# Maxima and sums turned by VectorE instead of TensorE, and GpSimd's additions split by head, in a two-layer attention kernel

## The chip, the core and the metric

The kernel runs on one core of a Trainium2 chip. The metric is the device time of one execution in microseconds (us). The engines of the core work in parallel and wait for each other by semaphores: TensorE (PE; its weight loads are listed as PEld), VectorE (DVE), ScalarE (ACT), GpSimd (POOL) and SyncE (SP), which issues nearly all DMAs here.

## What is computed

Two layers, each of a cross attention over a memory and a feed-forward part, on x of 8 batches x 512 rows x 512 columns:

```
x = x + tanh(g_xattn[0]) * attention(ctx, layernorm(x))      16 heads of 32, mask by length, bias b
x = x + tanh(g_ffn[0])   * tanh(layernorm(x) @ w @ w1 @ w2 + bias)
x = x + tanh(g_xattn[1]) * attention(ctx, layernorm(x))       8 heads of 64, mask by key
x = x + tanh(g_ffn[1])   * quantised_gated_ffn(layernorm(x))
attention = softmax(q k^T / sqrt(d) + bias + mask) v, its keys and values cut from ctx
```

The first three lines, with the last layernorm, are the first part of the kernel; the quantised gated feed-forward is the second part, which the change does not touch.

## The kernel before

**Phases, groups, slots.** The first part runs 16 phases, one for each layer and batch, in the order (0,0), (0,1), (1,0), (0,2), (1,1), (0,3) and so on to (1,7). A phase has 4 groups of 128 columns: 4 heads in layer 0, 2 heads in layer 1 (each as two stacks of 32 rows, so two matmuls per score). `Plan` writes the order of all engines' work by hand, in slots: a phase has 16 slots, one for each group `g` and key or query tile `j`. In slot s+4g+j TensorE makes the scores of 128 queries for each head ("S", line 373) and VectorE takes their row maxima (L602). Six slots later (`LAG_B`) the turned scores ("ST", L389: keys on partitions) are made with the maxima subtracted inside the matmul, ScalarE takes exponentials (L510), and one slot later TensorE multiplies by the values ("PV", L405). `GAPS` puts extra slots ahead of phase 2 and of the last phase, whose queries depend on the phase two before.

**The maxima's way.** After a group's last maximum VectorE splits the maxima into a high and a low part (`split_max`, L612, L614, in `mx`). TensorE turns them by four transposes ("maxT", L419) in slot s+4g+4, ScalarE copies the result to `rows` (L529), and SP sends it by one DMA per head into rows 96 and 97 of the stack `qs` (`max_to_rows`, L872); the first ST of the group waits for that.

**The sums' way.** GpSimd adds the exponentials of two key tiles for two heads at once (`add`, L731, into `acc`). In slot s+4g+11 TensorE adds over the partitions with a block of ones ("sums", L426: 8 matmuls of 512 columns in layer 0, 4 in layer 1, each recorded twice), ScalarE copies the sums (L535), in the next slot TensorE turns them ("sumT", four transposes, L463) and then the values ("back", L471). VectorE makes the reciprocals (L627 and L629, or L631), multiplies them by the gate (L635) and scales the values (L644).

**PSUM rings.** S, sumT and back share a ring of three banks which VectorE empties (`d_bank`, semaphores d_full and d_free). ST and the other jobs (maxT, sums, the query turns "qT" L433, "fT", "f") share a ring of two pairs of banks which ScalarE empties (a_full, a_free). All engines take their work in the written order, SP too.

**The chains.** Between them run the chains that make the next queries: SP loads x, VectorE takes statistics (L661, L663), GpSimd the root (L741 to L746), ScalarE normalises (L563), TensorE turns (qT), ScalarE copies twice into `cq` (L539, L540), GpSimd subtracts (L756), SP stores (`q_store`, L853) and later reads back (`q_rows`, L866, L867). The next query's copy into `cq` waits until the store has landed. Layer 0 has the feed-forward between (L438, L445, L670).

Of the kernel before, what the change touches and what calls it, by code (L numbers as in the profile page):

```python
# [21 lines left out]
F32 = mybir.dt.float32  # L22
# [11 lines left out]
P = 128  # L34
# [20 lines left out]
GAPS = 14, 14  # L55
# [22 lines left out]
class Plan:  # L78


    def __init__(self):
# [3 lines left out]
        for ph in range(NP):  # L85
            s = BASE[ph]
            for g in range(G):
# [4 lines left out]
                self.x[s + 4 * g + 4, 0] = "maxT", ph, g  # L92
                self.put(self.sp_end, s + 4 * g + 4, "max_rows", ph, g)
                end = s + 4 * g + LAG_B + 5
                self.x[end, 1] = "sums", ph, g
                self.put(self.d, end + 1, "sumT", ph, g)
                self.put(self.d, end + 1, "back", ph, g)
# [46 lines left out]
    def chains(self, ph):  # L144
        layer, b = PHASES[ph]
        s = BASE[ph]
        if not layer:
# [10 lines left out]
            for t in range(T):  # L158
                self.put(self.sp, at + 2 * t - 3 if b else FIRST_SLOT, "x_load", "q0", b, t)
                done = self.query(at + (2 if b else 1) * t, ph, t, "q0")  # L160
# [5 lines left out]
        end = s + 4 * (G - 1) + LAG_B + 7 + 4 * (ph == 1)  # L166
# [23 lines left out]
    def number(self):  # L190
# [4 lines left out]
        for s in self.slots:  # L195
            for what in self.pe_steps(s):
                (d if what[0] in ("S", "sumT", "back") else v if what[0] == "PV" else a).append(what)
# [36 lines left out]
def phase1(nc, sb, sem, dram, gates, psum, ident):  # L234
# [11 lines left out]
    sums = sb("sums", [P, S], F32)  # L246
    nmax = sb("nmax", [P, 2, 16], F32)
    mx = sb("mx", [P, 7 * T + P], F32R)
# [54 lines left out]
    def group(ph, g):  # L303
        return G * ph + g
# [54 lines left out]
    def pe_program(pe):  # L359
        def scores(ph, g, j, h):  # L360
# [9 lines left out]
            for i, k in enumerate(parts):  # L370
                last = i == len(parts) - 1
                K = ROWS_BIAS if last else ROWS_QK
                done = nc.tensor.matmul(d_bank(n), qs[0:K, g, k, P * j:P * j + P], kT[0:K, b % 2, 4 * g + k, :],  # L373
# [35 lines left out]
        def x_job(what):  # L409
# [5 lines left out]
            if kind == "maxT":  # L415
                g = what[2]
                pe.wait_ge(m_step, 2 * group(ph, g) + 2)
                for j in range(T):
                    done = nc.tensor.transpose(x_bank[:, P * j:P * j + P], mx[:, 8 * j:8 * j + P].bitcast(F32), ident[:, :])  # L419
            elif kind == "sums":  # L420
                g, hs = what[2], heads_of(ph)
                pe.wait_ge(acc_step, plan.ADD["add", ph, g, 1, hs // 2 - 1] + 1)
                for k in (0, 1):
                    for h in range(hs):
                        c = h if hs == 4 else 2 * k + h
                        done = nc.tensor.matmul(x_bank[32 * c:32 * c + 32, :], ones[:, :], acc[:, k, h, :],  # L426
                                                start=(hs == 2 or k == 0), stop=(hs == 2 or k == 1))
            elif kind == "qT":
# [29 lines left out]
        def sums_back(ph, g):  # L458
            n = plan.D["sumT", ph, g]
# [1321 lines left out]
```

## Time and profile before

| what | value |
|---|---|
| time, median of 3 runs | 2413.77 us (2411.94 to 2414.85) |
| the profiled execution | 2409.46 us, its span 2407.7 us |
| mean granted TensorE clock | 0.945 of full speed |
| busy share: PE, PEld, DVE, ACT, POOL | 86%, 56%, 60%, 52%, 41% |
| first part of the kernel | 0 to about 1450 us of the span |
| one phase of layer 0 and one of layer 1 together | about 162 us |

Busy shares are of the span. Starts in the views are in us from the span's start. In the views that group instructions, the numbers after the bar are busy us in total and mean ns of one, then the idle time of that engine just before them.

### The profile page before, as it was taken

To read this page: it belongs to the slowest core of one execution; us is meant where nothing else is said; L and a number is where in the kernel's file an instruction comes from. 1 tells how busy PE (TensorE), PEld (TensorE's weight loads), DVE (VectorE), ACT (ScalarE), POOL (GpSimd) and SP (SyncE) were. 2 spreads that over 40 slices of the span, in tenths; PEclk is the share of its full clock that TensorE was granted. 3 is DMA by queue.
4 is the path that set the end of the run, shared out by engine and by line. 5 is a ranking of instruction groups with operands and counts; after the bars stand their busy time and mean duration, and the time that the engine had idled before them with its cause. 6 is when DMAs were issued, how large, how long until landed. Compare 5 with 4: busy or idle time off the path is not lost. (4 is left out here: it accounts for less than half of the span.)

```text
span 2407.7 us, 28397 instructions
## 1 busy us (share of the span) xinstructions
PE 2070.9 (86%) x9663; PEld 1342.0 (56%) x9663; DVE 1434.2 (60%) x2184; ACT 1241.8 (52%) x1435; POOL 980.1 (41%) x1002
## 2 busy tenths in 40 slices
PE   2799699998999999989999676999999999049999
PEld 1554354544544544445445335788888777038887
DVE  3456247647556566575564438677656689975554
ACT  2355445646546456456465232222257756975554
POOL 3256545746738557467375343111113357000000
PEclk9999899999999999999999887999999999569999
DMA  7763358656755765665541515557459846945442
GB/s 193 199 136 73 101 142 172 155 139 162 172 142 132 174 155 154 141 174 144 148 120 41 152 35 202 201 193 257 154 192 320 299 152 246 339 155 166 159 151 84
DMA packets 239028, 398.79 MB, mean 166 GB/s; under 512 B 20458, under 2 KB 108666, under 8 KB 238108
## 3 DMA queue, kind: packets, MB, share of 16 engines
q1 hardware_dynamic: 238308, 395.92, 57.1%
q8 instruction: 78, 1.28, 0.2%
q10 hardware_dynamic: 576, 1.05, 0.1%
q14 instruction: 66, 0.54, 0.1%
HBM read 242.92 MB, written 153.21 MB: 165 GB/s over the span
## 5 line engine op out<-in xcount | busy, mean ns | idle before, releaser
L602 DVE TENSOR_REDUCE nmax<-psum 128x1 f32<-128x512 f32 x768 | 500.8, 685 | 390.1 <-PE psum L373 388.3
L731 POOL TENSOR_TENSOR acc<-p 128x1024 f32<-128x1024 f32 x192 | 455.4, 2382 | 235.7 <-PE psum L426 130.0
L510 ACT ACTIVATE p<-psum,key_bias 128x1024 f32<-128x1024 f32 x384 | 414.5, 1112 | 176.1 <-PE psum L389 161.1
L373 PE MATMUL psum<-kT,qs 102*128 102x512 f32 (+1 forms) x1024 | 393.2, 448 | 76.7 <-DVE nmax L602 42.9
L389 PE MATMUL psum<-qs,kT 98*128 98x512 f32 (+1 forms) x1024 | 315.6, 410 | 43.2 <-ACT cq L540 25.5
L373 PEld LDWEIGHTS psum<-kT,qs 102*128 102x128 f32 (+1 forms) x1024 | 193.5, 199 | 235.3 <-DVE nmax L602 129.6
L405 PE MATMUL psum<-p,v 128*32 128x512 f32 (+1 forms) x1536 | 283.7, 626 | 0.4 <-ACT p L510 0.4
L1331 PE MATMUL psum<-x_hl,gate_hl 128*128 128x512 f32 x1152 | 273.6, 396 | 4.9 <-issue 4.9
L1378 PE MATMUL psum<-w_hl,o_hl 128*128 128x512 f32 x1152 | 263.6, 391 | 4.8 <-issue 4.8
L1331 PE MATMUL psum<-x_hl,w_hl 128*128 128x512 f32 x1152 | 265.1, 392 | 1.2 <-ACT ev L1403 1.2
L389 PEld LDWEIGHTS psum<-qs,kT 98*128 98x128 f32 (+1 forms) x1024 | 190.8, 194 | 109.8 <-ACT cq L540 32.9
L1378 PEld LDWEIGHTS psum<-w_hl,o_hl 128*128 128x128 f32 x1152 | 217.8, 189 | 50.3 <-issue 4.9
L1331 PEld LDWEIGHTS psum<-x_hl,gate_hl 128*128 128x128 f32 x1152 | 217.0, 191 | 49.5 <-issue 5.3
L1331 PEld LDWEIGHTS psum<-x_hl,w_hl 128*128 128x128 f32 x1152 | 217.5, 189 | 47.0 <-ACT ev L1403 1.6
L1403 ACT ACTIVATE ev<-psum 128x1024 f32<-128x1024 f32 x96 | 97.9, 1021 | 269.9 <-PE psum L1331 254.4
L1684 POOL TENSOR_SCALAR sig<-work 128x1024 uint16<-128x1024 f32 x96 | 128.3, 1345 | 185.6 <-ACT work L1423 168.8
L563 ACT ACTIVATE xn<-x,rstd 128x512 f32<-128x512 f32 x128 | 102.4, 809 | 104.7 <-POOL rstd L746 93.2
L1644 DVE TENSOR_TENSOR o_hl<-uq,o_hl 128x1024 fp32r<-128x1024 int16 x48 | 58.8, 1225 | 128.0 <-ACT o_hl L1485 128.0
L445 PE MATMUL psum<-w_ffn,xnT 128*128 128x512 f32 x256 | 123.3, 626 | 0.0
L756 POOL TENSOR_TENSOR cq<-cq 128x512 fp32r<-128x512 f32 x61 | 77.9, 1278 | 91.8 <-ACT cq L540 91.7
L1423 ACT ACTIVATE work<-gate_q,numbers 128x1024 f32<-128x1024 int16 x96 | 106.7, 1143 | 12.7 <-POOL sig L1684 12.6
L1524 DVE TENSOR_REDUCE cols<-ev 128x1 f32<-128x1024 f32 x48 | 58.4, 1217 | 85.6 <-ACT ev L1403 85.5
(137 smaller groups left out, 2470.8 us busy)
## 6 DMA issues: line engine op xcount, KB each, us to landing
qs<-q_parts SPq DMA_DIRECT2D x192, 256.0 KB
raw_up<-up SPq DMA_DIRECT2D x90, 512.0 KB, 4.5
q_parts<-cq SPq DMA_DIRECT2D x122, 256.0 KB, 3.1
kT<-k_parts SPq DMA_DIRECT2D x96, 256.0 KB
gate<-ev SPq DMA_DIRECT2D x48, 512.0 KB, 3.3
work<-gate SPq DMA_DIRECT2D x48, 512.0 KB, 6.0
up<-ev SPq DMA_DIRECT2D x48, 512.0 KB, 3.2
x<-in_x SPq DMA_DIRECT2D x64, 256.0 KB, 5.3
```

The source lines that it names most:

```text
L373: done = nc.tensor.matmul(d_bank(n), qs[0:K, g, k, P * j:P * j + P], kT[0:K, b % 2, 4 * g + k, :], start=(i == 0), stop=last)
L389: done = nc.tensor.matmul(pair(n)[:, i, :], kT[0:K, b % 2, 4 * g + k, P * kc:P * kc + P], qs[0:K, g, k, :], start=(m == 0), stop=last)
L405: done = nc.tensor.matmul(o_bank[w * h:w * h + w, :], v[:, b % 2, kc, P * g + w * h:P * g + w * h + w], p[:, n % P_RING, h, :], start=(kc ...
L445: done = nc.tensor.matmul(x_bank, xnT[:, c, :], w_ffn[:, c, :], start=False, stop=(c == C - 1))
L510: nc.scalar.activation(p[:, m % P_RING, 2 * pr:2 * pr + 2, :], pair(n), ACT.Exp, bias=key_bias[:, layer, b, kc:kc + 1]).then_inc(a_free, 1)
L563: nc.scalar.activation(xn_tile(n), x_tile(x_key(kind, ph, t)), ACT.Identity, bias=rstd[:, n % 4, 2:3], scale=rstd[:, n % 4, 1:2]).then_inc ...
L602: nc.vector.tensor_reduce(nmax[:, group(ph, g) % 2, col:col + 1], d_bank(n), AX.X, ALU.max).then_inc(d_free, 1)
L731: nc.gpsimd.tensor_tensor(acc[:, k, hs, :], p[:, m % P_RING, hs, :], p[:, (m + 1) % P_RING, hs, :], ALU.add).then_inc(acc_step, 1)
L1331: last = nc.tensor.matmul(place[:, half, :], weights[:, 2 * s + half, a, c, :], x_hl[:, par, b, c, :], start=(t == 0), stop=(t == len(term ...
L1378: last = nc.tensor.matmul(psum[:, 4 * (b % 2) + j, :], o_hl[:, z % 2, a, 512 * i + P * j:512 * i + P * j + P], down_hl[:, 2 * s + i, b_, : ...
L1423: nc.scalar.activation(sigmoid_place(q), gate_q[:, m, :], ACT.Sigmoid, scale=sc["gate_scale"][:, 0:1]).then_inc(sigmoid_done, 1)
L1684: nc.gpsimd.tensor_scalar(sig[:, q % SIGS, :], sigmoid_place(q), SIG, 1.0, ALU.mult, ALU.mult).then_inc(sig_done, 1)
```

## The change

The maxima: `mx` becomes four blocks of 32 columns, VectorE turns them itself (32x32 blocks, into `mx_rows`), and four DMAs per group send 128 columns each. The queries of a score tile become every fourth one, so the stationary operand of S is read with a step of four. maxT and its ScalarE copy are gone.

The sums: TensorE's ones-matmuls now go to a `d_bank`, with the queries spread over the four blocks of 32 partitions (8 matmuls, 512 columns in layer 0, 256 in layer 1). VectorE turns that bank (`totals`), takes reciprocals, and the gate is multiplied in by the scaling instruction. sumT, the ScalarE copy and the separate gate product are gone; "sums" and "back" follow each other in slot s+4g+11, one slot earlier for "back".

GpSimd's addition becomes two, of one head each. The two gaps have 12 slots instead of 14, the chains behind a phase begin one slot earlier, and the first layer's queries of batch 2 and later come every third slot instead of every second.

```diff
--- before.py
+++ after.py
@@ -52,7 +52,7 @@
-GAPS = 14, 14
+GAPS = 12, 12
...
@@ -89,12 +89,10 @@
-                self.x[s + 4 * g + 4, 0] = "maxT", ph, g
...
-                self.x[end, 1] = "sums", ph, g
-                self.put(self.d, end + 1, "sumT", ph, g)
-                self.put(self.d, end + 1, "back", ph, g)
+                self.put(self.d, end, "sums", ph, g)
+                self.put(self.d, end, "back", ph, g)
...
@@ -156,14 +154,15 @@
-                self.put(self.sp, at + 2 * t - 3 if b else FIRST_SLOT, "x_load", "q0", b, t)
-                done = self.query(at + (2 if b else 1) * t, ph, t, "q0")
+                step = 3 if b > 1 else 2 if b else 1
+                self.put(self.sp, at + step * t - 3 if b else FIRST_SLOT, "x_load", "q0", b, t)
+                done = self.query(at + step * t, ph, t, "q0")
...
-        end = s + 4 * (G - 1) + LAG_B + 7 + 4 * (ph == 1)
+        end = s + 4 * (G - 1) + LAG_B + 6 + 4 * (ph == 1)
...
@@ -194,7 +193,7 @@
-                (d if what[0] in ("S", "sumT", "back") else v if what[0] == "PV" else a).append(what)
+                (d if what[0] in ("S", "sums", "back") else v if what[0] == "PV" else a).append(what)
...
@@ -243,9 +242,10 @@
-    sums = sb("sums", [P, S], F32)
+    totals = sb("totals", [P, S], F32)
...
-    mx = sb("mx", [P, 7 * T + P], F32R)
+    mx = sb("mx", [P, T, 32], F32R)
+    mx_rows = sb("mx_rows", [P, P], F32)
...
@@ -370,7 +370,7 @@
-                done = nc.tensor.matmul(d_bank(n), qs[0:K, g, k, P * j:P * j + P], kT[0:K, b % 2, 4 * g + k, :],
+                done = nc.tensor.matmul(d_bank(n), qs[0:K, g, k, j:S:T], kT[0:K, b % 2, 4 * g + k, :],
...
@@ -412,20 +412,7 @@
-            if kind == "maxT":
-                g = what[2]
-                pe.wait_ge(m_step, 2 * group(ph, g) + 2)
-                for j in range(T):
-                    done = nc.tensor.transpose(x_bank[:, P * j:P * j + P], mx[:, 8 * j:8 * j + P].bitcast(F32), ident[:, :])
-            elif kind == "sums":
-                g, hs = what[2], heads_of(ph)
-                pe.wait_ge(acc_step, plan.ADD["add", ph, g, 1, hs // 2 - 1] + 1)
-                for k in (0, 1):
-                    for h in range(hs):
-                        c = h if hs == 4 else 2 * k + h
-                        done = nc.tensor.matmul(x_bank[32 * c:32 * c + 32, :], ones[:, :], acc[:, k, h, :],
-                                                start=(hs == 2 or k == 0), stop=(hs == 2 or k == 1))
-            elif kind == "qT":
+            if kind == "qT":
...
@@ -455,12 +442,15 @@
-        def sums_back(ph, g):
-            n = plan.D["sumT", ph, g]
-            taken(pe, ("sums", ph, g))
+        def sums(ph, g):
+            n, hs = plan.D["sums", ph, g], heads_of(ph)
+            pe.wait_ge(acc_step, plan.ADD["add", ph, g, 1, hs // 2 - 1] + 1)
...
-            for j in range(T):
-                done = nc.tensor.transpose(d_bank(n)[:, P * j:P * j + P], sums[:, P * j:P * j + P], ident[:, :])
+            for k in (0, 1):
+                both = acc[:, k, 0:hs, :].rearrange("p h (j i a) -> p i h j a", j=T, i=4)
+                for i in range(4):
+                    done = nc.tensor.matmul(d_bank(n)[32 * i:32 * i + 32, 0:P * hs].rearrange("p (h j a) -> p h j a", h=hs, j=T),
+                                            ones[:, :], both[:, i], start=(k == 0), stop=(k == 1))
...
@@ -483,8 +473,8 @@
-                elif what[0] == "sumT":
-                    sums_back(*what[1:])
+                elif what[0] == "sums":
+                    sums(*what[1:])
...
@@ -492,7 +482,7 @@
-        return 16 * sum(heads_of(i) for i in range(ph + 1))
+        return 64 * (ph + 1)
...
@@ -521,19 +511,7 @@
-            if kind == "maxT":
-                k = group(ph, what[2])
-                if k:
-                    was = divmod(k - 1, G)
-                    act.wait_ge(m_in[was[1]], max_rows(was[0]))
-                done = nc.scalar.activation(rows[0:8, :], x_bank[0:8, :], ACT.Copy)
-            elif kind == "sums":
-                k = group(ph, what[2])
-                if k:
-                    was = divmod(k - 1, G)
-                    act.wait_ge(d_full, plan.D["sumT", was[0], was[1]] + 1)
-                done = nc.scalar.activation(sums[:, :], x_bank, ACT.Copy)
-            elif kind == "qT":
+            if kind == "qT":
...
@@ -606,45 +584,38 @@
+                dve.wait_ge(m_step, 3 * k)
+            nc.vector.tensor_copy(mx[:, :, 0:hs], values).then_inc(m_step, 1)
+            dve.wait_ge(m_step, 3 * k + 1)
+            nc.vector.tensor_tensor(mx[:, :, hs:2 * hs], values, mx[:, :, 0:hs].bitcast(F32), ALU.subtract).then_inc(m_step, 1)
+            dve.wait_ge(m_step, 3 * k + 2)
+            if k:
...
-                filled(dve, ("maxT", was[0], was[1]))
-            parts = mx[:, 0:8 * T].rearrange("p (t c) -> p t c", t=T)
-            nc.vector.tensor_copy(parts[:, :, 0:2 * hs:2], values).then_inc(m_step, 1)
-            dve.wait_ge(m_step, 2 * k + 1)
-            nc.vector.tensor_tensor(parts[:, :, 1:2 * hs:2], values, parts[:, :, 0:2 * hs:2].bitcast(F32),
-                                    ALU.subtract).then_inc(m_step, 1)
+                dve.wait_ge(m_in[was[1]], max_rows(was[0]))
+            nc.vector.transpose(mx_rows[:, :].rearrange("p (a j) -> p j a", j=T), mx[:, :, :].bitcast(F32)).then_inc(m_step, 1)
...
-            n, k, hs = plan.D["sumT", ph, g], group(ph, g), heads_of(ph)
-            layer = PHASES[ph][0]
+            n, k, hs = plan.D["sums", ph, g], group(ph, g), heads_of(ph)
...
-            totals = d_bank(n).rearrange("p (t c r) -> p t c r", t=T, c=4)[:, :, :, 0]
-            inv = rinv[:, 0:T * hs].rearrange("p (t h) -> p t h", h=hs)
-            if hs == 2:
-                nc.vector.tensor_reduce(inv, totals.rearrange("p t (k h) -> p t h k", k=2), AX.X, ALU.add).then_inc(d_free, 1)
-                dve.wait_ge(d_free, n + 1)
-                nc.vector.reciprocal(inv, inv).then_inc(r_step, 1)
-            else:
-                nc.vector.reciprocal(inv, totals).then_inc(d_free, 1)
-                dve.wait_ge(d_free, n + 1)
-                dve.sem_inc(r_step, 1)
-            dve.wait_ge(r_step, 2 * k + 1)
-            nc.vector.tensor_scalar(rinv[:, 0:T * hs], rinv[:, 0:T * hs], gates[:, layer:layer + 1], None,
-                                    ALU.mult).then_inc(r_step, 1)
+            nc.vector.transpose(totals[:, 0:P * hs], d_bank(n)[:, 0:P * hs]).then_inc(d_free, 1)
+            dve.wait_ge(d_free, n + 1)
+            nc.vector.reciprocal(rinv[:, 0:T * hs].rearrange("p (t h) -> p h t", h=hs),
+                                 totals[:, 0:P * hs:32].rearrange("p (h t) -> p h t", h=hs)).then_inc(r_step, 1)
...
+            layer = PHASES[ph][0]
...
-            dve.wait_ge(r_step, 2 * k + 2)
+            dve.wait_ge(r_step, k + 1)
...
-            nc.vector.tensor_tensor(o_sb[:, :, P * g:P * g + P].rearrange("p t (h d) -> p t h d", h=hs),
-                                    d_bank(n).rearrange("p (t h d) -> p t h d", t=T, h=hs),
-                                    rinv[:, 0:T * hs].rearrange("p (t h) -> p t h", h=hs).unsqueeze(3).broadcast_to(
-                                        [P, T, hs, P // hs]), ALU.mult).then_inc(d_free, 1)
+            nc.vector.scalar_tensor_tensor(o_sb[:, :, P * g:P * g + P].rearrange("p t (h d) -> p t h d", h=hs),
+                                           d_bank(n).rearrange("p (t h d) -> p t h d", t=T, h=hs), gates[:, layer:layer + 1],
+                                           rinv[:, 0:T * hs].rearrange("p (t h) -> p t h", h=hs).unsqueeze(3).broadcast_to(
+                                               [P, T, hs, P // hs]), ALU.mult, ALU.mult).then_inc(d_free, 1)
...
@@ -711,7 +682,7 @@
-                (inverse if what[0] == "sumT" else scaled)(*what[1:])
+                (inverse if what[0] == "sums" else scaled)(*what[1:])
...
@@ -725,11 +696,11 @@
-                filled(pool, ("sums", was[0], was[1]))
+                pool.wait_ge(d_full, plan.D["sums", was[0], was[1]] + 1)
...
-            hs = slice(2 * pr, 2 * pr + 2)
-            nc.gpsimd.tensor_tensor(acc[:, k, hs, :], p[:, m % P_RING, hs, :], p[:, (m + 1) % P_RING, hs, :],
-                                    ALU.add).then_inc(acc_step, 1)
+            for h in (2 * pr, 2 * pr + 1):
+                done = nc.gpsimd.tensor_tensor(acc[:, k, h, :], p[:, m % P_RING, h, :], p[:, (m + 1) % P_RING, h, :], ALU.add)
+            done.then_inc(acc_step, 1)
...
@@ -763,7 +734,7 @@
-        nc.gpsimd.memset(mx[:, :].bitcast(F32), 0.0).then_inc(prep_pool, 1)
+        nc.gpsimd.memset(mx[:, :, :].bitcast(F32), 0.0).then_inc(prep_pool, 1)
...
@@ -867,10 +838,11 @@
-            taken(sp, ("maxT", ph, g))
-            for h in range(heads_of(ph)):
-                sp.dma_start(qs[ROWS_QK:ROWS_MAX, g, stacks(ph, g, h)[-1], :].bitcast(F32),
-                             rows[2 * h:2 * h + 2, :].bitcast(F32)).then_inc(m_in[g], 16)
+            hs, layer = heads_of(ph), PHASES[ph][0]
+            sp.wait_ge(m_step, 3 * group(ph, g) + 3)
+            for i in range(4):
+                sp.dma_start(qs[ROWS_QK:ROWS_MAX, g, layer::1 + layer, P * i:P * i + P].bitcast(F32),
+                             mx_rows[32 * i:32 * i + 2 * hs, :]).then_inc(m_in[g], 16)
...
```

## Rows read from the trace of the kernel before

**Rows 1.** Stretches: busy us of PE, PEld, DVE, ACT, POOL; clock; DMA.
```profile
300.00:1300.00 1000.00, 922.64 (x4473) 482.18 (x4472) 593.16 (x1111) 556.48 (x703) 601.20 (x644) 0.97 0.61 148
...
400.00:481.00 81.00, 73.64 (x406) 38.47 (x405) 51.34 (x97) 50.40 (x63) 61.52 (x61) 0.98 0.62 149
```

**Rows 2.** Waits of TensorE from 100 to 1400 us: total us, times, longest.
```profile
PE psum L373 <- DVE nmax L602: 40.4, 38, 3.3
PE psum L389 <- ACT cq L540: 25.5, 16, 3.5
...
PE psum L389 <- DMA qs<-rows: 7.6, 8, 2.4
```

**Rows 3.** Timeline of TensorE at a group's end: start, us, work.
```profile
541.01 0.60 PE L419 MATMUL psum<-ident,mx 128*128 128x128 f32 x4
541.45 0.60 PE L463 MATMUL psum<-ident,sums 128*128 128x128 f32 x4
541.89 0.60 PE L471 MATMUL psum<-ident,oT 128*128 128x128 f32 x4
```

**Rows 4.** Waits of SP's DMA queue, 100 to 1400 us, and its timeline there.
```profile
SPq L872 <- ACT rows L529: 395.1, 59, 22.3
...
542.30 2.42 SPq L872 DMA_DIRECT2D qs<-rows  x4
544.76 0.95 SPq L853 DMA_DIRECT2D q_parts<-cq  x2
```

**Rows 5.** Timelines of VectorE and of ScalarE around that wait.
```profile
533.18 0.18 DVE L614 TENSOR_TENSOR mx<-nmax,mx 128x16 fp32r<-128x16 f32 x1
...
548.38 0.60 ACT L539 ACTIVATE cq<-psum 128x512 fp32r<-128x512 f32 x1 [3.57 <-DMA q_parts<-cq]
```

**Rows 6.** Timeline in the first gap.
```profile
274.43 0.81 ACT L563 ACTIVATE xn<-x,rstd 128x512 f32<-128x512 f32 x1 [2.37 <-POOL rstd L746]
...
276.84 3.64 PE L426 MATMUL psum<-acc,ones 128*32 128x512 f32 x16 [5.44 <-POOL acc L731]
...
280.41 1.11 PE L433 MATMUL psum<-ident,xn 128*128 128x128 f32 x4
```

**Rows 7.** Timeline of TensorE: the sums of a layer-0 and a layer-1 group.
```profile
467.95 1.92 PE L426 MATMUL psum<-acc,ones 128*32 128x512 f32 x16
483.36 1.07 PE L426 MATMUL psum<-acc,ones 128*32 128x512 f32 x8
```

**Rows 8.** Groups of VectorE by shape: busy us, mean ns, idle before.
```profile
L644 DVE TENSOR_TENSOR o_sb<-psum,rinv 128x512 f32<-128x512 f32 x64 | 44.3, 692 | 6.7 <-PE psum L471 0.4
L1654 DVE SCALAR_TENSOR_TENSOR res<-psum,numbers,res 128x512 f32<-128x512 f32 x32 | 21.8, 743 | 6.5 <-PE psum L1378 6.5
L635 DVE TENSOR_SCALAR rinv<-rinv,gates 128x16 f32<-128x16 f32 x32 | 16.2, 505 | 4.8
L635 DVE TENSOR_SCALAR rinv<-rinv,gates 128x8 f32<-128x8 f32 x32 | 11.2, 350 | 1.1
L631 DVE RECIPROCAL rinv<-psum 128x16 f32<-128x16 f32 x32 | 8.3, 258 | 80.8 <-PE psum L463 80.8
L629 DVE RECIPROCAL rinv<-rinv 128x8 f32<-128x8 f32 x32 | 6.5, 203 | 1.1
L627 DVE TENSOR_REDUCE rinv<-psum 128x8 f32<-128x16 f32 x32 | 5.6, 175 | 86.1 <-PE psum L463 86.1
```

**Rows 9.** Groups of GpSimd by shape.
```profile
L731 POOL TENSOR_TENSOR acc<-p 128x1024 f32<-128x1024 f32 x192 | 455.4, 2382 | 235.7 <-PE psum L426 130.0 <-ACT p L510 105.7
L756 POOL TENSOR_TENSOR cq<-cq 128x512 fp32r<-128x512 f32 x61 | 77.9, 1278 | 91.8 <-ACT cq L540 91.7
```

**Rows 10.** TensorE's matmul pairs and loads: two timeline rows, then two of lines.
```profile
552.70 0.63 PE L389 MATMUL psum<-qs,kT 98*128 98x512 f32 x2
...
L373 PEld LDWEIGHTS psum<-kT,qs x1024: 186/190/338, 42.7 to 1408.5; 102*128 102x128 f32 x86, 96*128 96x128 f32 x85
L389 PE MATMUL psum<-qs,kT x1024: 387/395/803, 91.6 to 1425.9; 98*128 98x512 f32 x86, 96*128 96x512 f32 x85
```

## Prediction

> **What bounds the kernel now.** I read the busy times by stretch first. In 1000 us of the first part TensorE has a matmul in flight for 922.6 us, against 593 for VectorE, 556 for ScalarE and 601 for GpSimd [rows 1]. So TensorE is the bound there: what leaves its queue shortens the stretch, unless another engine makes it wait. Only 77.4 of the 1000 us are idle. The waits of TensorE say for whom: VectorE's maxima (40.4 us between 100 and 1400 us), ScalarE's copies of the turned queries (25.5) and the DMA that brings the maxima (7.6) [rows 2]. The second part is not touched and I count nothing there.
>
> **What leaves TensorE's queue.** At a group's end the four turns of the maxima, the four of the sums and the four of the values start 0.44 us after each other (541.01, 541.45, 541.89) [rows 3]; each record is 0.60 long, but their ends overlap the next work, so 0.44 is what four turns cost. The kernel has 16 phases of 4 groups, so 64 groups: maxT and sumT go, 64 x 2 x 0.44 = **-56.3 us**. With them go two ScalarE copies per group; ScalarE has spare time, so I count them at nothing; they would only have cost if they were kept and ScalarE were full.
>
> **What the shorter way of the maxima releases.** SP takes its work in order and stands for 395 us in all at the DMA of the maxima, waiting for ScalarE's copy [rows 4]. One case: VectorE had split the maxima at 533.36 [rows 5], but the four DMAs were issued from 542.30 on, and the store of a query behind them only at 544.76 [rows 4]; ScalarE then stood 3.57 us for that store to land before it could copy the next query, until 548.38 [rows 5], and TensorE's next ST stood behind that copy. After the change SP waits for VectorE's turn alone, which can be done some 0.3 us after the split. So the store goes out about 8 us earlier, and this kind of stall ends. The wait on the DMA itself (7.6) ends too, although layer 1 then issues four DMAs instead of two. For the other part of the 25.5, the queries of layer 0, the spacing of three slots instead of two works the same way. I take the whole 7.6 and 15 of the 25.5: **-22.6 us** (bounds 0, if other waits take their place, and -33.1). What is late next is VectorE's maxima.
>
> **The gaps.** Two slots fewer remove no work, since empty slots take no time; I count the number itself at nothing. The order is worth something once: in the first gap the last query's normalised rows are ready at 275.24, but its turn starts at 280.41, because the sums stand before it in TensorE's queue and wait for GpSimd [rows 6]. In the new order the sums come after the slot's turns. The difference, 5.2 us, is on the way to the next phase: **-5 us** (0 to -5.2). The second gap I count at nothing.
>
> **What it adds to TensorE.** In layer 0 the sums remain 8 matmuls of 512 columns, 1.92 us; in layer 1 there were 4, 1.07 us [rows 7]. Now there are 8 of half the width: the same columns, with more starts. Four waves of four cost 1.92 at full width and two cost 1.07, so a wave is 0.42 and the rest 0.23. If the half wave takes half the time, the layer-1 sums stay at 1.07; if it takes a full one's, they are 1.92, 32 x 0.85 = 27 us more. I take 0.1 each, near the lower end, since the columns are the same: **+3 us**.
>
> **What it adds to VectorE.** No turn of VectorE is in the trace. Instructions with 16 and with 512 elements per partition last 0.175 and 0.692 [rows 8], which is 1.04 ns per element; so I estimate 0.29 us for the turn of the maxima (128 elements), 0.425 for that of layer 1's sums (256) and 0.69 for layer 0's (512). A faster pass over two elements at once would make these half, a slower one no bound that rows give. Layer 0 per group: before, reciprocal 0.258, gate 0.505, scaling 0.692 = 1.455; after, turn 0.69, reciprocal 0.258, scaling with the gate 0.743 (the nearest row is L1654) = 1.69, so +0.23. Layer 1: before 0.175 + 0.203 + 0.350 + 0.692 = 1.42; after 0.425 + 0.203 + 0.743 = 1.37, so -0.05 [rows 8]. With the turned maxima the sum is 32 x 0.23 - 32 x 0.05 + 64 x 0.29 = +24 us of VectorE. It lies in VectorE's 407 idle us of 1000 [rows 1], but at a group's end the ring of three banks ties TensorE to it. Between 0 and 24 I let a third show, **+8 us**: elsewhere VectorE waits for TensorE.
>
> **What it adds to GpSimd.** An addition of 1024 columns lasts 2.382 us, an instruction of the same kind with 512 lasts 1.278 [rows 9], so the pair is 2.56, +0.17 for each of 192, 33 us in all, plus the starts. GpSimd has 40% idle time [rows 1], and I count it at nothing (bounds 0 and, in layer 0, its own rival below).
>
> **Sum.** -56.3 - 22.6 - 5 + 3 + 8 = -73 us. The profiled execution was 2409.5 us (its span 2407.7), which gives 2336.5; the median of the runs is 4.3 above that execution, so I forecast **2341 us**. With every term at its best it is -95, 2319. At their worst the terms are 22.6 (waits), 5 (gap), 24 (half waves) and 16 (VectorE) away; they have separate causes, so I add them by squares, 37 us, and the forecast's own range is 2319 to 2378.
>
> **The rivals.**
>
> *VectorE's ring takes part of it back.* The first bank of a group's end comes free after a turn of 0.69 us instead of a reciprocal of 0.258, 0.43 later, and every S behind it needs a bank. If TensorE is held by that in all 64 groups (27 us) and all 24 us of VectorE's extra work show, it is 51 - 8 = 43 us worse than the forecast, **2384**. For it: the maxima are already the largest wait [rows 2]. Against it: by the third score after the sums TensorE has spent over 1 us on other work.
>
> *GpSimd becomes the bound in layer 0.* In a layer-0 phase it is busy for 61.5 of 81 us [rows 1]. Sixteen pairs at 0.17 more make 64.3, in a phase that shrinks to about 76: 85%. If its additions hold the sums, 32 groups x 4 x 0.17 = 22 us come back, **2363**; it decides where an addition ends after TensorE has reached the sums. Against it: its largest idle time was waiting for TensorE's sums [rows 9], which now come no later.
>
> *The stepped weights cost more than all is worth* (slower). All 1024 S matmuls now load weights with a step of four elements, 16 bytes. A weight load's record lasts 0.190 us; two ST matmuls take 0.63 and one 0.395 [rows 10], so a matmul comes every 0.235. As long as a load fits there, it is hidden. If it doubles to 0.38, 0.145 x 1024 = 148 us appear, and the time is **2489**. It decides from a load of 0.235 + 73/1024 = 0.31 us. Against it: four turns with the same 128 columns take 0.44 [rows 3], so a load can repeat every 0.11, and doubled it would still fit; then it costs nothing. No row shows a stepped load. The Trainium skill, "Advanced Engine Details and Errata", section "SBUF Cachelines", says that reads need at least two hits on a 16-byte line and pay a penalty when each goes to another line, which is this step; it names no size, and by its rule this rival has the mechanism for itself.
>
> *No effect.* If the turns had only filled waits, the time would stay at 2414; the 92% speak against it.
>
> **How the numbers follow.** Forecast 0.57, VectorE's ring 0.13, GpSimd 0.11, stepped weights 0.15, no effect 0.04. A measurement of this kernel can tell about 0.2%, 5 us, from no change. Faster: 0.57 + 0.13 + 0.11 = 0.81; same 0.04; slower 0.15. The range goes from the forecast's best case to just past the ring rival, 2319 to 2392, and leaves out the slower case and no effect, 0.19.
>
> **What would show it.** Right: the two phases of a pair some 8 us shorter, no rows of L419 and L463 or their copies, SP's wait for the maxima far below 395 us, the wait of ST on the copies of queries near zero, S matmuls still 0.235 apart. Wrong: S matmuls further apart with longer weight loads; TensorE's wait for maxima well over 40 us; waits of the sums or of ScalarE's exponentials on GpSimd; VectorE's turns much longer than 0.29, 0.425 and 0.69.

## The result and the profile after

The changed kernel takes 2388.3 us (median of 4 runs, 2383.7 to 2391.7) against 2414.3 for the kernel before, timed beside it: a ratio of 0.9892 [0.9872, 0.9911], 26 us or 1.1% less. The sign was right, the size about a third of the forecast. The profiled execution has a span of 2387.8 us; the table and the rows below are of it.

| start of | before | after |
|---|---|---|
| phase 2 (first S) | 294.3 | 278.2 |
| phase 14 | 1244.6 | 1230.2 |
| phase 15 | 1360.7 | 1344.2 |
| end of the span | 2407.7 | 2387.8 |

So 16 of the 20 us between the two spans are there before phase 2 begins. From phase 2 to phase 14, where most of the removed turns stood, the changed kernel is no faster (952 us against 950).

First the groups of instructions by shape (columns as in [rows 8]), for S, the sums, the turns and GpSimd's additions:

```profile
L373 PE MATMUL psum<-kT,qs 102*128 102x512 f32 x768 | 340.5, 475 | 57.3 <-DVE nmax L580 50.0 <-DMA kT<-k_bias 6.8
L373 PEld LDWEIGHTS psum<-kT,qs 102*128 102x128 f32 x768 | 234.1, 315 | 156.1 <-DVE nmax L580 132.4 <-issue 7.5 <-DVE o_sb L615 2.7
...
L452 PE MATMUL psum<-acc,ones 128*32 128x256 f32 x512 | 35.2, 394 | 2.7 <-POOL acc L702 2.7
...
L595 DVE STREAM_TRANSPOSE mx_rows<-mx 128x128 f32<-128x128 f32 x64 | 26.8, 419 | 2.4 <-DVE mx L590 0.3
...
L603 DVE STREAM_TRANSPOSE totals<-psum 128x512 f32<-128x512 f32 x32 | 23.0, 717 | 89.2 <-PE psum L452 89.2
...
L603 DVE STREAM_TRANSPOSE totals<-psum 128x256 f32<-128x256 f32 x32 | 14.4, 449 | 77.2 <-PE psum L452 77.1
...
L615 DVE SCALAR_TENSOR_TENSOR o_sb<-psum,gates,rinv 128x512 f32<-128x512 f32 x64 | 48.1, 751 | 7.3 <-PE psum L461 0.9
...
L702 POOL TENSOR_TENSOR acc<-p 128x512 f32<-128x512 f32 x384 | 485.8, 1288 | 338.0 <-PE psum L452 219.3 <-ACT p L500 111.4 <-ACT cq L518 7.2
```

VectorE's and GpSimd's new instructions cost nearly what was estimated, but for the turn of the maxima (0.419 us instead of 0.29). The stepped weight load does not cost what a load did: 0.309 us in the median, where [rows 10] show 0.190 (columns as there):

```profile
L373 PEld LDWEIGHTS psum<-kT,qs x1024: 307/309/338, 41.7 to 1391.4; 102*128 102x128 f32 x86, 96*128 96x128 f32 x85
```

Then the waits of TensorE and of SP's queue between 100 and 1400 us (columns as in [rows 2] and [rows 4]):

```profile
PE psum L373 <- DVE nmax L580: 52.6, 22, 4.7
PE psum L373 <- DMA qs<-q_pick: 13.8, 2, 10.4
...
PE psum L389 <- DMA qs<-mx_rows: 9.6, 7, 2.5
PE psum L389 <- ACT cq L518: 7.9, 7, 1.8
...
SPq L844 <- DVE mx_rows L595: 170.7, 37, 16.5
```

SP stands 171 us at the maxima instead of 395, and TensorE's wait for ScalarE's copies fell from 25.5 to 7.9. But the wait for VectorE's maxima grew from 40.4 to 52.6, with single stalls of 4.7 us, and the DMA of the maxima is still waited for. One of those stalls in the timeline (start, duration, work, idle time before it):

```profile
1034.69 2.53 POOL L735 TENSOR_TENSOR x<-x,o_sb 128x512 f32<-128x512 f32 x2
...
1035.87 2.46 DVE L580 TENSOR_REDUCE nmax<-psum 128x1 f32<-128x512 f32 x4
1037.18 2.51 POOL L702 TENSOR_TENSOR acc<-p 128x512 f32<-128x512 f32 x2
...
1040.95 0.20 POOL L717 TENSOR_TENSOR rstd<-rstd 128x1 f32<-128x1 f32 x1
1041.18 0.81 ACT L541 ACTIVATE xn<-x,rstd 128x512 f32<-128x512 f32 x1 [2.29 <-POOL rstd L717]
...
1042.03 0.69 DVE L647 TENSOR_REDUCE yall<-xn 128x1 f32<-128x512 f32 x1 [3.71 <-ACT xn L541]
...
1044.10 2.48 DVE L580 TENSOR_REDUCE nmax<-psum 128x1 f32<-128x512 f32 x4
...
1044.83 0.81 PE L373 MATMUL psum<-kT,qs 102*128 102x512 f32 x1 [4.63 <-DVE nmax L580]
...
1047.28 3.39 PE L452 MATMUL psum<-acc,ones 128*32 128x512 f32 x16
```

Read it backwards. TensorE waits for a bank that VectorE should empty (L580). VectorE had finished its maxima at 1038.33 (1035.87 + 2.46), but the next work in its order is the maximum of a normalised tile (L647, "y_max"), and it stands there 3.71 us for ScalarE; ScalarE waits for GpSimd's root (L717); and GpSimd reached that root late, having gone from additions of exponentials to additions to x and back without a pause. The engine named in the wait (VectorE) is two steps away from the engine that was late: VectorE waited for ScalarE, and ScalarE for GpSimd. Such a stall of 4.6 us occurs five times between 300 and 1400 us; in the kernel before, the stalls of this sort are 1.6 us.

The matmuls behind the stall are slow: sums that took 1.92 us [rows 7] take 3.39. The stretches show the granted clock (columns as in [rows 1]):

```profile
1026.00:1040.00 14.00, 13.47 (x79) 8.18 (x71) 11.49 (x23) 7.21 (x8) 12.64 (x11) 1.00 0.50 102
1040.00:1045.00 5.00, 0.36 (x2) 0.17 (x1) 2.19 (x4) 2.63 (x3) 4.46 (x9) 0.85 0.42 155
1045.00:1052.00 7.00, 7.00 (x33) 2.43 (x34) 3.45 (x9) 1.11 (x1) 1.25 (x2) 0.62 0.84 200
...
501.10:1149.62 648.52, 597.82 (x2772) 331.50 (x2770) 401.19 (x737) 331.87 (x400) 415.44 (x529) 0.94 0.63 154
```

The clock is full before the stall, and after 5 us with 0.36 us of TensorE work it is at the half level (1.2 instead of 2.4 GHz) for most of the next 7. The last row covers four pairs of phases, from the start of phase 5 to that of phase 13. The same eight phases before:

```profile
508.87:1158.89 650.02, 597.13 (x2898) 311.03 (x2897) 384.35 (x720) 364.72 (x464) 399.24 (x433) 0.97 0.62 154
```

This pair of rows is the riddle: 126 fewer matmul records (256 turns gone, 128 records of half-width sums more), and TensorE is as busy as before (597.8 against 597.1). I split each by the granted clock: busy time at half level, counted as half, gives the work at full speed. A "pair" is one phase of layer 0 and one of layer 1, the stretch above divided by four:

| kernel | pair, us | idle | at half clock | work at full speed |
|---|---|---|---|---|
| before | 162.5 | 13.2 | 10.2 | 144.3 |
| after | 162.1 | 12.7 | 18.8 | 140.7 |

A pair has eight groups, so the turns took 8 x 0.88 = 7.0 us out of it; the work fell by only 3.6, and the half-clock time ate that. (Of the time at half clock 0.3 and 1.4 us are idle and stand in both columns.)

### The profile page after: what moved, and what is told of

The parts are those of the page before. It is cut to its first block and busy times, and to the rows that moved or that the text cites. A ratio compares the mean times of both kernels' runs of the same rounds, so it can differ in the third digit from the quotient of the medians.

```text
span 2387.8 us, 27822 instructions
## 1 busy us (share of the span) xinstructions
PE 2067.4 (87%) x9407; PEld 1378.8 (58%) x9407; DVE 1470.9 (62%) x2216; ACT 1173.4 (49%) x1307; POOL 1016.5 (43%) x1194
## 3 DMA queue, kind: packets, MB, share of 16 engines
q10 hardware_dynamic: 576, 1.05, 0.1%
## 5 line engine op out<-in xcount | busy, mean ns | idle before, releaser
L580 DVE TENSOR_REDUCE nmax<-psum 128x1 f32<-128x512 f32 x768 | 501.8, 685 | 346.2 <-PE psum L373 343.1
L702 POOL TENSOR_TENSOR acc<-p 128x512 f32<-128x512 f32 x384 | 485.8, 1288 | 338.0 <-PE psum L452 219.3
L373 PE MATMUL psum<-kT,qs 102*128 102x512 f32 (+1 forms) x1024 | 427.4, 486 | 75.8 <-DVE nmax L580 54.8
L373 PEld LDWEIGHTS psum<-kT,qs 102*128 102x128 f32 (+1 forms) x1024 | 292.9, 313 | 229.3 <-DVE nmax L580 183.6
L405 PE MATMUL psum<-p,v 128*32 128x512 f32 (+1 forms) x1536 | 293.0, 648 | 3.3 <-ACT p L500 2.2
L389 PEld LDWEIGHTS psum<-qs,kT 98*128 98x128 f32 (+1 forms) x1024 | 198.2, 199 | 77.7 <-DMA qs<-mx_rows 15.6
L603 DVE STREAM_TRANSPOSE totals<-psum 128x512 f32<-128x512 f32 (+1 forms) x64 | 37.3, 583 | 166.4 <-PE psum L452 166.3
L452 PE MATMUL psum<-acc,ones 128*32 128x512 f32 (+1 forms) x1024 | 107.5, 542 | 5.6 <-POOL acc L702 5.6
```

Source lines behind the costliest of these rows:

```text
L373: done = nc.tensor.matmul(d_bank(n), qs[0:K, g, k, j:S:T], kT[0:K, b % 2, 4 * g + k, :], start=(i == 0), stop=last)
L389: done = nc.tensor.matmul(pair(n)[:, i, :], kT[0:K, b % 2, 4 * g + k, P * kc:P * kc + P], qs[0:K, g, k, :], start=(m == 0), stop=last)
L405: done = nc.tensor.matmul(o_bank[w * h:w * h + w, :], v[:, b % 2, kc, P * g + w * h:P * g + w * h + w], p[:, n % P_RING, h, :], start=(kc ...
L452: done = nc.tensor.matmul(d_bank(n)[32 * i:32 * i + 32, 0:P * hs].rearrange("p (h j a) -> p h j a", h=hs, j=T), ones[:, :], both[:, i], st ...
L580: nc.vector.tensor_reduce(nmax[:, group(ph, g) % 2, col:col + 1], d_bank(n), AX.X, ALU.max).then_inc(d_free, 1)
L702: done = nc.gpsimd.tensor_tensor(acc[:, k, h, :], p[:, m % P_RING, h, :], p[:, (m + 1) % P_RING, h, :], ALU.add)
```

## The experiments

Ratios are to the kernel before, timed beside each; "pair" is the stretch of phases 5 to 12, divided by four, in the one profiled execution of a kernel.

**The stepped weights.** e1 puts the S weights of the changed kernel side by side, e6 steps by two elements (in both, as in e5, e12 and e15, the maxima reach the columns of other queries); e2 steps the weights of the kernel before, where ScalarE's copy then puts the maxima back in order.

```diff
-  qs[0:K, g, k, j:S:T]
+  qs[0:K, g, k, P * j:P * j + P]                                       # e1; e2 is the reverse, on the kernel before (its copy not shown)
+  qs[0:K, g, k, 256 * (j // 2) + j % 2:256 * (j // 2) + 256:2]         # e6
```

> The changed kernel with S reading its 128 weights packed instead of every fourth one, and nothing else: the maxima then go to the columns of other queries, so the shift inside the softmax is another one (the amount of work is the same). Theory A (stepped weight loads, 0.20 to 0.31 us by the two traces, give back most of the gain): 2388 falls by 30 to 60, to 2328 to 2358, and the mean weight load of S goes back to 0.20. Theory B (VectorE stands at a queued instruction for GpSimd's roots, and TensorE with it): within 8 us of 2388, loads shorter all the same. Theory C (the split additions keep GpSimd late): within 8 us of 2388.

> The kernel before, with S reading every fourth query as weights, and ScalarE's copy of the turned maxima putting them back in order. Theory A: 2414 rises by 30 to 80, to 2444 to 2494. Theories B and C: 2414 within 6 us.

> The changed kernel with S reading every second query of a block of 256 as weights (8 bytes apart instead of 16; the maxima again in other queries' columns). If a load only suffers when each read goes to another 16-byte line: mean load 0.20 to 0.21 us and the time of the packed kernel, 0.98 to 0.99 of the kernel before. If a load's time grows with the step: 0.24 to 0.28 us, and a time between the packed and the changed kernel.

e1: 0.9848 [0.9812, 0.9884], loads 0.203 us. e6: 0.9843 [0.9813, 0.9873], loads 0.211. e2: 1.0090 [1.0061, 1.0118], +22 us. e6 came as expected; e1 and e2 lie between the forecasts of theory A and of B and C. The loads of S in e1 and then in e6:

```profile
L373 PEld LDWEIGHTS psum<-kT,qs 102*128 102x128 f32 x768 | 155.5, 203 | 174.5 <-DVE nmax L580 139.2 <-issue 7.7 <-DVE o_sb L615 4.0
```

```profile
L373 PEld LDWEIGHTS psum<-kT,qs 102*128 102x128 f32 x768 | 161.8, 211 | 175.2 <-DVE nmax L580 141.0 <-issue 7.2 <-DVE o_sb L615 4.4
```

The loads and matmuls of S in e2 by shape, and ScalarE's copy of the maxima:

```profile
L373 PE MATMUL psum<-kT,qs 102*128 102x512 f32 x768 | 343.8, 476 | 39.9 <-DVE nmax L602 32.6 <-DMA kT<-k_bias 6.8
...
L373 PEld LDWEIGHTS psum<-kT,qs 102*128 102x128 f32 x768 | 234.5, 315 | 124.2 <-DVE nmax L602 90.7 <-issue 17.9 <-DVE o_sb L644 2.7
...
L529 ACT ACTIVATE rows<-psum 8x512 fp32r<-8x512 f32 x64 | 69.5, 1086 | 53.9 <-PE psum L419 53.7
```

A step of 16 bytes costs a load 0.11 us, a step of 8 bytes 0.01. TensorE's work at full speed rises by 4.3 us per pair in e2 and falls by 3.8 in e1: about the difference between the 7.0 that the turns took out and the 3.6 that arrived. So the stepped loads are real work. How much of e2's 22 us (15 to 28) is theirs alone was not separated: the copy of the maxima takes 1.086 us there instead of 0.584, 32 us of ScalarE in all, though TensorE's wait for the DMA of the maxima fell (7.6, then 5.1 us) and that for ScalarE's copies stayed (25.5, then 26.0). In the changed kernel taking the stepped loads away gains 11 us, and e1's interval overlaps that of the changed kernel.

**The stalls at y_max.** One slot later for that maximum, in the changed kernel (e3), with e1's weights (e5), and in the kernel before (e11):

```diff
-                self.claim_dve(at, "y_max", ph, t)
+                self.claim_dve(at + 1, "y_max", ph, t)
```

> The changed kernel with VectorE's maxima of the second layernorm's output (y_max) queued one slot later, so that VectorE doesn't stand in front of them waiting for ScalarE and GpSimd. Theory B: the stalls of 4.6 us (five in the trace) go, with the half-clock stretches behind them, 25 to 50 us, 2338 to 2363. Theory A: only what the stalls themselves are, under 20 us. Theory C: as A.

> The changed kernel with both edits: packed weights for S (the maxima again in other queries' columns) and y_max queued one slot later. If stepped loads and VectorE's wait are two separate costs, the gains add up: 11 to 23 and 24 off 2388, 2338 to 2356, about the forecast. If they are one stall seen twice, no faster than the later y_max alone: 2358 to 2370.

> The kernel before with that same one-slot move of the maxima of the normalised rows and nothing else. If the wait of VectorE at these maxima is something the change brought about (the stalls of TensorE there were 1.6 us before and 4.6 after, five times), moving it gains at most 1.6 x 8 = 13 us: 2400 to 2412. If the kernel before loses as much there as the changed one does, it gains 20 to 30 us as in e3: 2380 to 2392, and then e3's gain is no part of the explanation.

e3: 2358.8 us, 0.9791 [0.9758, 0.9825]; e5: 0.9784 [0.9753, 0.9814]; e11: 0.9924 [0.9897, 0.9950]. TensorE's waits in e3:

```profile
PE psum L452 <- POOL acc L702: 21.2, 8, 3.8
PE psum L373 <- DVE nmax L580: 21.1, 20, 2.4
```

The long stalls are gone and the wait for the maxima fell from 52.6 to 21.1, but the wait for GpSimd's additions rose from 4.1 to 21.2. Two things follow. The kernel before gains 18 us by the same move (12 to 25), the changed kernel 24, so this stall is mostly not a cost of the change. And e5 equals e3 (2 us apart, good to some 10): with the stall gone, faster loads gain nothing more that could be told, a pair stays at 157.7 us. Gains that don't add up point to another engine that sets the pace.

**Parts of GpSimd's load.** e4 makes one addition of two heads again, e7 spreads the additions to x and the statistics of layer 1 over four slots:

```diff
-            for h in (2 * pr, 2 * pr + 1):
-                done = nc.gpsimd.tensor_tensor(acc[:, k, h, :], ...)
+            hs = slice(2 * pr, 2 * pr + 2)                               # e4
+            nc.gpsimd.tensor_tensor(acc[:, k, hs, :], ...)
...
-            self.put(self.pool, end + t // 2, "x_add", ph, t)
+            self.put(self.pool, end + (t if layer else t // 2), "x_add", ph, t)      # e7, the statistics likewise
```

> The changed kernel with GpSimd's additions for two heads at once again, 192 instead of 384. Theory C: 15 us or more faster, the 4.6 us stalls gone, since GpSimd comes to its roots earlier. Theory A: within 8 us of 2388. Theory B: between 0 and 15 faster, as GpSimd's roots come 0.2 us earlier per addition.

> The changed kernel with GpSimd's four additions of the attention's result (x_add) after a layer-1 phase in four slots instead of two, and the statistics behind them. If GpSimd's bunched work is what VectorE and TensorE wait for: the 4.6 us stalls shrink to under 2.5 us and 10 to 30 us go. If only VectorE's order matters: within 8 us of 2388, as VectorE still stands at y_max.

e4: 0.9864 [0.9821, 0.9906], stalls of 4.2 us instead of 4.6; e7: 0.9885 [0.9858, 0.9912], stalls of 3.0 to 3.6. Neither alone can be told from the changed kernel; the stalls did not go as theory C and e7's first case had it.

**The order in the first gap.** e8 puts the query's turn ahead of the sums in the kernel before, where a slot has both:

> The kernel before, where a slot has both sums and a query's turn, with the turn first. By the forecast's term for the first gap: 5 us faster, phase 2 begins at 289 instead of 294. Rival (the gap's shorter time in the changed kernel comes from other things, the earlier chain or GpSimd): within 2 us.

1.0006 [0.9992, 1.0021], the rival's case. Phase 2 starts at 286.1 instead of 294.3 in its trace, and by phase 15 3.7 us of the 8 are left.

**Dead turns.** To ask whether TensorE's queue sets the length, the turns of the values are made three times into the same bank, 56 us of queue as in the removed turns: on the changed kernel (e9), on e3 (e10) and on the kernel before (e17).

```diff
-            for j in range(T):
+            for j in (0, 1, 2, 3) * 3:
                 done = nc.tensor.transpose(d_bank(n)[:, P * j:P * j + P], oT[:, P * j:P * j + P], ident[:, :])
```

> The changed kernel, with eight more dead turns of the values per group on TensorE (each of the four made three times into the same bank): as much TensorE work as the change took out with maxT and sumT, in one place, at 0.11 us each, 64 x 8 x 0.11 = 56 us of queue. Theory A (TensorE is still what bounds a pair of phases; the 56 us were really gained and something else, the stepped loads and the stalls at the maxima, cost as much): 2388 + about 50 = 2430 to 2445. Theory B (after the change GpSimd and VectorE set the pace of a pair, and TensorE's queue has slack): under 2410, +0 to +20. In the changed kernel TensorE stands idle for 12.7 us of a 162.1-us pair, so B has room for 12.7 / 5.4 of the 7 us per pair.

> The same dead turns, with VectorE's maxima of the normalised rows one slot later (the kernel of e3, 2358.8 us, 157.6 us per pair). Theory A: 2358.8 + about 50 = 2400 to 2415, pair 164. Theory B (157.6 is a floor that other engines set): 2360 to 2375.

> The kernel before with the same eight dead turns of the values per group (56 us more in TensorE's queue). The prediction takes TensorE as the bound of the kernel before and 0.11 us per turn taken out as time won: then putting as many in costs as much, 2410 + 45 to 56 = 2455 to 2466. If idle time and half-clock time give way as in e9 and e15 (9 us each): 2415 to 2430, and the term of -56.3 was wrong for the kernel before already, not only because of what the change brings with it.

e9: 0.9946 [0.9927, 0.9965], 13 us by the ratios, 9 by the medians. e10: 0.9855 [0.9821, 0.9888], 15 by the ratios against e3. e17: 1.0100 [1.0083, 1.0117], 24 us (20 to 28), just above the second of its two forecasts and far below the first. The eight phases in e9 and then in e17:

```profile
501.86:1149.48 647.62, 610.57 (x3028) 355.93 (x3026) 399.16 (x736) 331.95 (x400) 414.81 (x529) 0.97 0.62 154
```

```profile
511.87:1167.81 655.94, 615.03 (x3154) 336.22 (x3153) 385.61 (x720) 364.48 (x464) 399.63 (x433) 0.98 0.61 153
```

Four pairs hold 28 us of added turns, and in e9 the stretch did not grow (647.6 against 648.5). The work at full speed rose by 6.8 us per pair; idle time fell by 3.4 and half-clock time by 7.7, which is worth half of it. TensorE's share of 92% was no bound: part of it was matmuls at half clock, and that part gives way when there is more work. In the kernel before, 56 us of queue cost 24; in its trace the eight phases grew by 6 (655.9 against 650.0), and most of the rest came behind them. These runs add turns in one place; taking the turns out of the kernel before, and nothing else, was not tried.

**GpSimd's additions cut, on both kernels.** e13 and e14 add only 128 of the 512 columns of each head, in the changed kernel and in the one before:

```diff
-  acc[:, k, h, :], p[:, m % P_RING, h, :], p[:, (m + 1) % P_RING, h, :]
+  acc[:, k, h, 0:P], p[:, m % P_RING, h, 0:P], p[:, (m + 1) % P_RING, h, 0:P]
```

> The changed kernel with GpSimd's additions of the exponentials cut to 128 of their 512 columns (the other sums stay at one, so the output is not the reference's). By the rows of 512 and 1024 columns an addition of 128 lasts about 0.45 us instead of 1.288: 48 x 0.84 = 40 us of GpSimd less in a pair of phases. If GpSimd sets the pace: the pair falls from 162.1 to 152 to 156, the stalls at the maxima of the normalised rows end, the clock rises, and the time is 2305 to 2345. If GpSimd's pace is nothing to it (the stepped loads and VectorE's own work are the whole loss): 2375 to 2390.

> The kernel before with the same cut (256 of 1024 columns for two heads, about 0.72 us instead of 2.38, 40 us of GpSimd less in a pair). If TensorE bounded the kernel before, as the prediction has it, this gains little more than e11 did: 2375 to 2400. If GpSimd set the pace there too: 2340 to 2365. The difference of e13 to this run is what the change is worth where GpSimd doesn't matter: the prediction's terms, with the stepped loads taken at 33 us, make that -56 - 23 - 5 + 3 + 8 + 33 = -40.

e13: 2336.6 us, 0.9695 [0.9672, 0.9717]; e14: 2389.8 us, 0.9914 [0.9886, 0.9943]. The eight phases in e13:

```profile
486.03:1105.67 619.64, 586.84 (x2772) 331.55 (x2770) 397.22 (x737) 330.22 (x400) 256.41 (x529) 0.96 0.66 161
```

And a stall at y_max in e13, the order of VectorE's work being that of the changed kernel:

```profile
1003.72 1.39 DVE L647 TENSOR_REDUCE yall<-xn 128x1 f32<-128x512 f32 x2 [1.28 <-ACT xn L541]
...
1005.76 0.62 PE L373 MATMUL psum<-kT,qs 102*128 102x512 f32 x1 [1.49 <-DVE nmax L580]
```

VectorE stands there for 1.28 us instead of 3.71 and TensorE for 1.49 instead of 4.63, which bears out that GpSimd was the late engine. The same relief gains 21 us before the change and 48 after it (0.9695 / 0.9892 = 0.980). GpSimd cost both kernels time, the changed one 27 us more (each ratio is good to 5 to 7 us, this difference to some 10). e14's 2389.8 us lies where its expectation put a kernel before that TensorE bounds; with e17's 24 of 56 us this suggests that neither engine alone set that kernel's time. With the relief in both, the change is worth 0.9695 / 0.9914 = 0.978, 53 us, twice what it showed.

**The pieces together.** e12 has the weights of e1, y_max of e3, the additions of e4 and the spreading of e7; e15 adds dead turns to it; e16 is e12 with the change's own stepped weights; e18 is the kernel before with the two moves of the plan (y_max, x).

> The changed kernel with S weights side by side (so maxima reach other queries' columns, as in e1), the maxima of the normalised rows one slot later (e3), GpSimd's additions for two heads again (e4) and its additions to x spread over four slots (e7). If what is left of TensorE's waits after e5 (a pair of 157.7 us, with 2.9 us per pair spent waiting for GpSimd's additions) is GpSimd's pace where additions, additions to x and roots fall together: the pair falls to 153 to 155, 2325 to 2345. If the floor lies elsewhere (VectorE at a group's end, ScalarE's exponentials): 157 and 2350 to 2360.

> The kernel of e12 with the eight dead turns per group of e9 (56 us of TensorE's queue). If TensorE bounds again once the other waits are eased: 2332 + 40 to 56 = 2372 to 2388. If another engine still sets the pace: 2332 + 5 to 20 = 2337 to 2352.

> The kernel of e12 with the change's stepped S weights back: maxima of the normalised rows one slot later, additions of two heads in one, additions to x spread over four slots. It computes the reference. If the stepped loads are hidden again where another engine sets the pace (as e5 against e3): 2332 to 2340. If TensorE bounds there: + 33 us, 2355 to 2370.

> The kernel before with the maxima of the normalised rows one slot later and the additions to x spread over four slots: the same moves of the plan as e16 has beside the change. e11 (the first move alone) gave 0.9924; the second was worth nothing on the changed kernel (e7). If the moves are worth the same with and without the change: 0.988 to 0.994, and the change itself is then worth 0.9737 / 0.991 = 0.983, -41 us, in a plan that suits it, against 0.989 in its own. If they are worth more without it: below 0.985, and the change is worth no more than it showed.

e12: 2332.2 us, 0.9665 [0.9632, 0.9698]. e15: 0.9703 [0.9681, 0.9725]. e16: 2343.5 us, 0.9737 [0.9710, 0.9764]. e18: 0.9894 [0.9872, 0.9915]. e12 and e15 came out where another engine than TensorE sets the pace, e18 where the moves are worth as much before as after. What could not be told from nothing alone (e4, e7) gives 29 us together on top of e5 (0.9665 / 0.9784), as would be where several waits of the same late engine stand one behind the other. The stepped weights cost 17 us there (e16 against e12, good to some 10; between e16's two forecasts). With whole additions the change is worth 0.9737 / 0.9894 = 0.984, 38 us, in a plan that gives GpSimd room, against 26 in its own. e16 keeps the maxima in their own columns and beats both kernels: 63 us less than before by its ratio.

## Why the prediction was partly wrong

- **"What leaves TensorE's queue shortens the stretch" (-56.3): this step failed.** It read a busy share of 92% as a bound. e17 prices 56 us of TensorE's queue, added, at 24 in the kernel before, e9 at 9 to 13 in the changed one. The 8% of idle time were read, but not the half-clock time in the busy part, nor that half-clock time would grow as the work shrank (10.2, then 18.8 us per pair). Removal is seen best in e1, the change without stepped loads: 7.3 us of work per pair are gone there, and the pair is 4.7 shorter in its trace (157.8 us, in an execution of 2366.7 us where the median is 2373.5).
- **The stepped weights, counted at nothing: wrong.** The rival had the mechanism, but not the size of the load (it took 0.38 us and said that it decides from 0.31; the median measured is 0.309). Its price did not follow: the excess of 0.31 over 0.235 us for all 1024 loads makes 77 us, e2 shows 22 with the longer copy, e16 against e12 17. Nor does the argument against it hold, that turns repeat every 0.11 us and a doubled load would cost nothing. The Trainium skill, "Advanced Engine Details and Errata", section "SBUF Cachelines", asks for two hits on a 16-byte line; e1, e2 and e6 agree in the loads: 0.20 us with four hits, 0.21 with two, 0.31 with one.
- **GpSimd counted at nothing: wrong.** The addition's price was right (1.288 for each half). The rival looked for it at the sums, in layer 0; the wait came by way of the roots, ScalarE and VectorE's y_max, under the name of VectorE's maxima. The 40% idle time was an average over a pair. e13 against e14 puts what GpSimd costs with the change above what it cost before at 27 us; how much of that is the splitting itself is open, since undoing it alone (e4) gained 7 us, not clear of nothing.
- **The waits (-22.6): half right.** SP's stand fell to 171 us and TensorE's wait for the copies by 17.6, as forecast. ScalarE's own wait for the stores hardly fell (40.9, then 34.6 us): what freed TensorE may then have been the wider spacing of the queries, which was not tried alone. The wait for the DMA of the maxima did not end (7.6, then 9.6), and the maxima were indeed "late next": +12.2.
- **The first gap (-5): too small.** It counted the order alone; the text took the gap's two slots and the chains' earlier start for nothing. The last query's turn started at 262.46 instead of 280.41 [rows 6]. In the trace of before and then of after, the first S of phase 2:

```profile
294.30 2.08 PE L373 MATMUL psum<-kT,qs 96*128 96x512 f32 x4 [11.71 <-DMA qs<-q_pick]
```

```profile
278.16 5.45 PE L373 MATMUL psum<-kT,qs 96*128 96x512 f32 x14 [3.44 <-DMA qs<-q_pick]
```

  That is 16 us, of which e8 (the order) shows 8 in the trace and none in the time. The two kinds of slots were not tried one by one, and whether all 16 last to the end is not shown either.
- **The half waves of layer 1 (+3) and VectorE's turns (+8): the sizes were near.** Layer 1's sums take 1.05 to 1.07 us. The turns take 0.419, 0.449 and 0.717 against 0.29, 0.425 and 0.69; only that of the maxima is well over. With it VectorE's extra work is some 10 us larger than forecast. The ring rival's 2384 came near the measured time by luck: within 3 us behind the turns of the values, where it has TensorE wait for a bank, TensorE stood idle for VectorE for 3.2 us in all 64 groups before and not at all after; within 6 us it was 20.8 and 22.3. The stated range holds the measured time only because it was drawn past that rival.

The measured pieces do not add up to -26, since they are not independent (e3, e5, e12). In the changed kernel relief of GpSimd is worth most (48 us), the stepped loads 11 to 17, and 56 us of TensorE's queue only 9 to 15 (e9, e10).

## What to carry to other kernels

A high busy share of TensorE is a bound only if added work costs its full length: put dead work in before counting on what a removal will save, and split the busy time by granted clock first. When the wait of a busy engine names a second engine, follow that one's idle time back to the engine that was late; here it was two steps further. And when easements gain nothing one by one, try them together before giving any of them up.

## What the runs showed of the hardware

Work added to TensorE need not lengthen a kernel's steady stretch: in e9 it did not, and not in e15 either. e15 has 6.5 us more TensorE work per pair than e12, at full speed, and a pair of 152.7 us instead of 154.3; its idle time is 4.5 us less and its half-clock time 5.1 instead of 12.8. That the stretch got shorter is not shown: the times of e12 go from 2320.6 to 2336.0 us, and its trace is of the execution of 2336.0; those of e15 go from 2331.0 to 2339.1, and its trace is of the one of 2331.0. By the ratios the whole execution of e15 was 9 us longer, good to some 10. The eight phases in e12 and then in e15:

```profile
490.41:1107.49 617.08, 571.20 (x2771) 286.43 (x2769) 404.98 (x737) 330.21 (x400) 401.11 (x433) 0.96 0.65 162
```

```profile
491.57:1102.23 610.66, 582.76 (x3027) 309.35 (x3025) 400.40 (x736) 330.61 (x400) 401.54 (x433) 0.98 0.65 164
```

Which of the two falls first, the idle time or the half-clock time, the runs do not tell.
